# Shared-expert tiles run two batches behind the adapters, experts run as full and half tiles with weights on chip

## The edit

The kernel is one pipeline of steps. In step s the adapter of batch s and the shared tile of batch s-2 run on all engines; the normalised rows are split into f16 halves, and a transposing DMA turns them for PE. Ranks are worked out in five groups of batches, and the scatters follow each group. The 39 tiles of 256 rows become 25 of 256 and 21 of 128 rows, 16 full ones first. Expert weights are read from HBM twice, once for their size and once to be split, and then stay in SBUF, all eight experts; they are split in an order of size guessed after batch 14, one unit per full tile. PE addresses them through a register that holds the expert's rank. Expert rows come from HBM by transposing DMAs. GELU works in place in PSUM, and ScalarE also makes most high halves. The reciprocal root is made on POOL by three Newton steps.

```diff
-NF = 2 * B * S // TS
-NX = NF - 1 + NE
-FULL = (2 * B * S - NE * (TS - 1)) // TS
-SLOTS = NX * TS
...
+FULLS = -(-(ROWS - NE * (TS - 1)) // TS)
+HALVES = (ROWS - FULLS * TS + NE * (P - 1)) // P
...
+LEAD = 16
+KINDS = "s" * B + "f" * LEAD + "hhf" * (FULLS - LEAD) + "h" * (HALVES - 2 * (FULLS - LEAD))
-FE = B
-
+LAG = 2
+STEPS = NK + LAG + 2
+EARLY = 3
+
+GROUPS = [(0, 4), (4, 8), (8, 12), (12, 14), (14, 16)]
...
+def split_tick(v):
+    return (-4, -2)[v] if v < 2 else 4 * (v - 2) + 1
+
+
+def split_units(k, c):
+    return [v for v in range(NV) if 4 * (k - B) + c == split_tick(v)] if k < B + LEAD else []
...
+        wall = sb("wall", [P, NE * 4096], F32)
...
+        xT = sb("xT", [P, XSLOTS, 4, TS], F16)
...
+            def turn_rows(b):
+                sp.wait_ge(v_row, b + 1)
+                if b >= XSLOTS:
+                    sp.wait_ge(p_h, 4 * (b - XSLOTS + 1))
+                    sp.wait_ge(p_lg, b - XSLOTS + 1)
+                for j in range(2):
+                    sp.dma_start_transpose(xT[:, b % XSLOTS, :, j * P:(j + 1) * P],
+                                           xr[:, 2 * b + j, 0:2 * D]).then_inc(d_xt[b % XSLOTS], 16)
...
+            def load_rows(k):
+                n = k - B
+                rows = P * blocks(k)
...
+                sp.dma_start_transpose(xT[:, k % XSLOTS, :, 0:rows], xs_h[bass.ds(r, rows), 0:2 * D]).then_inc(d_xt[k % XSLOTS], 16)
...
+            def root(b):
+                r = rs[:, b % 2, :, :]
+                pool.wait_ge(v_mv, b + 1)
+                pool.tensor_scalar(r[:, 2, :], r[:, 0, :], -0.5, None, ALU.mult).then_inc(q_own, 1)
+                next(own)
+                for it in range(3):
+                    pool.tensor_tensor(r[:, 3, :], r[:, 1, :], r[:, 1, :], ALU.mult).then_inc(q_own, 1)
+                    pool.wait_ge(q_own, next(own))
+                    pool.tensor_tensor(r[:, 3, :], r[:, 3, :], r[:, 2, :], ALU.mult).then_inc(q_own, 1)
+                    pool.wait_ge(q_own, next(own))
...
+            def scatters(s):
+                count = 0
+                while todo and s >= GROUPS[0][1] + LAG and 2 * todo[0][0] + todo[0][1] < limit and (s >= B or count < 4):
+                    scatter(*todo.pop(0))
+                    count += 1
...
+            def unit_high(v):
+                r, m = v // 2, v % 2
+                wait_staged(act, NU + v)
+                act.wait_ge(v_usc, v + 1)
...
+                act.activation(we[:, r, m, 0, :], stage[:, v % 2, :], ACT.Copy, scale=usc[:, v % 2:v % 2 + 1]).then_inc(a_high, 1)
...
+            def gelu(k, c):
+                for i in range(512 // w):
+                    ch = c * (512 // w) + i
+                    t = act.activation(G[f % 4][:, i * w:(i + 1) * w], G[f % 4][:, i * w:(i + 1) * w],
+                                       ACT.Gelu_apprx_tanh, bias=pr[:, ch:ch + 1], scale=pr[:, 8:9])
...
+                    act.activation(hh[:, f % 8, :], G[f % 4][:, :], ACT.Copy, scale=pr[:, 9:10]).then_inc(a_hh, 1)
...
+            def statistics(b):
...
+                dve.tensor_tensor(BK[:, :], BK[:, :], yb[b % 2], ALU.add).then_inc(v_y, 1)
...
+            def low_rows(b):
+                dve.wait_ge(a_hi, b + 1)
+                dve.scalar_tensor_tensor(xr[:, 2 * b:2 * b + 2, D:2 * D], xl[b % 3].rearrange("p (j d) -> p j d", j=2), XS,
+                                         xr[:, 2 * b:2 * b + 2, 0:D], ALU.mult, ALU.subtract).then_inc(v_row, 1)
...
+            def guess():
...
+            def full_tables():
...
+            def half_tables():
...
+                dve.scalar_tensor_tensor(hl[:, f % 8, :], G[f % 4][:, :], pr[:, 9:10], hh[:, f % 8, :],
+                                         ALU.mult, ALU.subtract).then_inc(v_low, 1)
...
+            for s in range(STEPS):
+                k = s - LAG
+                if 0 <= k - 2 < NK:
+                    evacuate(k - 2)
...
+                if half:
+                    splits(0)
+                if s < B:
+                    statistics(s)
+                if s == 0:
+                    constants()
+                if half == 2:
+                    splits(1)
+                if s < B:
+                    centre(s)
+                if s < 2:
+                    unit_scale(s)
+                for u in sum_units(s):
+                    unit_scale(u)
+                if half == 2:
+                    splits(2)
+                if s < B:
+                    normalise(s)
+                if half:
+                    splits(2 * half - 1)
+                if B <= k + 1 < NK:
+                    select(k + 1)
+                if s == 0:
+                    gate()
+                if 0 <= k < B:
+                    top_two(k)
+                for g in group_at(k):
+                    choices(g)
+                if s < B:
+                    low_rows(s)
+                if s < 2:
+                    shared_low(s)
+                for g in group_at(k):
+                    weights(g)
...
+            def weights_of(k):
+                if KINDS[k] == "s":
+                    return [[wsh[:, m, h, :] for h in range(2)] for m in range(2)]
+                if k - B < EARLY:
+                    return [[we[:, 0, m, h, :] for h in range(2)] for m in range(2)]
+                return [[we[:, bass.ds(slot[k], 1), m, h, :].rearrange("p a n -> p (a n)") for h in range(2)] for m in range(2)]
...
+            def gemm1(k, c):
+                xh, xo = halves(k)
+                W = weights_of(k)[0]
+                f = first_fill(k) + c
+                per = 8 // fills(k)
+                w = 512 // per
+                if f >= 4:
+                    pe.wait_ge(v_low, f - 3)
+                for i in range(per):
+                    ch = c * per + i
+                    terms = [(q, h, v) for q in range(2) for h, v in ((0, xh), (0, xo), (1, xh))]
+                    for n, (q, h, v) in enumerate(terms):
+                        t = pe.matmul(G[f % 4][:, i * w:(i + 1) * w], W[h][:, q * 1024 + ch * P:q * 1024 + (ch + 1) * P],
+                                      v[:, q, 0:w], start=n == 0, stop=n == 5)
+                t.then_inc(p_h, 1)
+
+            def gemm2(k):
+                W = weights_of(k)[1]
...
             for s in range(STEPS):
+                k = s - LAG
+                if s < B:
+                    down(s)
+                half = fills(k) // 2 if 0 <= k < NK else 0
+                if half:
+                    ready(k)
+                for c in range(half):
+                    gemm1(k, c)
+                if s < B:
+                    up(s)
+                if s == 0:
+                    constants()
+                    unit_bound(0)
+                if s == 1:
+                    unit_bound(1)
+                for u in sum_units(s):
+                    unit_bound(u)
+                for c in range(half, 2 * half):
+                    gemm1(k, c)
+                if 0 <= k < B:
+                    logits(k)
+                if 0 <= k - 1 < NK:
                     gemm2(k - 1)
+                for g in group_at(k):
+                    ranks(g)
```

More of the change, by code:

```diff
@@ L35 @@
+NK = len(KINDS)
+LAG = 2
+STEPS = NK + LAG + 2
+EARLY = 3
+GROUPS = [(0, 4), (4, 8), (8, 12), (12, 14), (14, 16)]
+NG = len(GROUPS)
+GUESS = 3
 UNITS = [(NE, 0), (NE, 1)] + [(e, m) for e in range(NE) for m in range(2)]
 NU = len(UNITS)
[L37 to L50, removed]
@@ L53, in evacuated, with fills, first_fill, high_on_act @@
-def evacuated(k):
-    return sum(KINDS[i] == KINDS[k] for i in range(k + 1))
+NV = 2 * NE
+XSLOTS, ASLOTS, MSLOTS = 6, 10, 8
+def fills(k):
+    return 2 if KINDS[k] == "h" else 4
+def first_fill(k):
+    return sum(fills(i) for i in range(k))
+OWNER = [k for k in range(NK) for _ in range(fills(k))]
+def high_on_act(f):
+    k = OWNER[f]
+    c = f - first_fill(k)
+    if KINDS[k] == "s":
+        return True
+    return c != fills(k) - 1
+def act_highs(f):
+    return sum(high_on_act(i) for i in range(f + 1))
@@ new lines, in blocks, with added, biased, turned @@
+def blocks(k):
+    return 1 if KINDS[k] == "h" else 2
+def added(n):
+    return 16 * sum(blocks(B + i) for i in range(n))
+def biased(n):
+    return sum(blocks(B + i) for i in range(n))
+def turned(k):
+    return sum(32 if KINDS[i] == "s" else 16 for i in range(k + 1) if i % XSLOTS == k % XSLOTS)
+def table_index(k):
+    same = sum(KINDS[i] == KINDS[k] for i in range(B, k))
+    return same if KINDS[k] == "f" else FULLS + same
+def abs_step(u):
+    return u if u < 4 else {4: 3, 5: 4, 6: 4}.get(u, u - 2)
@@ new lines, in abs_units, with sum_units, last_sum, group_at @@
+def abs_units(s):
+    return [u for u in range(2, NU) if abs_step(u) == s]
+def sum_units(s):
+    return [u for u in range(2, NU) if abs_step(u) + 1 == s]
+def last_sum(u):
+    return u if u < 2 else sum_units(abs_step(u) + 1)[-1]
+def split_tick(v):
+    return (-4, -2)[v] if v < 2 else 4 * (v - 2) + 1
+def split_units(k, c):
```

(284 more changed lines are left out.)

1149 lines of the change are left out of this document (503 added, 646 removed).

## What the kernel has to compute

```python
# per batch b, p = itok[b]
z = relu(x @ down_w[p] + down_b[p])
y = x + z @ up_w[p] + up_b[p]
xl = layernorm(y, eps=1e-5) * ln_g[p] + ln_b[p]
# per token
probs = softmax(xl @ gate_w + gate_b)
v, idx = top_k(probs, 2);  v = v / (sum(v) + 1e-9)
mlp = lambda t, e: gelu(t @ w1[e] + b1[e]) @ w2[e] + b2[e]
out = x + xl + mlp(xl, shared) + sum_q v[q] * mlp(xl, idx[q])
```

## Where the time went without the edit

| | |
|---|---|
| time, median of 3 (lowest, highest) | 816.21 us (813.05, 816.68) |
| the profiled execution, span from first to last instruction | 807.0 us |
| PE busy in the span | 706.4 us (88%) |
| DVE, ACT, POOL busy | 550.9, 358.1, 349.1 us |
| mean granted TensorE clock | 0.896 |
| read from and written to HBM | 135.56 MB, 43.77 MB |

### Profiler output for the unedited kernel

One profiled execution on the slowest core, in us unless ns is written; L12 is line 12 of the kernel. 1 busy time (PEld: TensorE's weight loads), 2 busy tenths in 40 slices (PEclk: granted clock), 3 DMA queues, 4 the chain that ended last, 5 costly groups with the idle time before them and its releaser, 6 DMA issues.

```text
span 807.0 us, 16381 instructions
## 1 busy us (share of the span) xinstructions
PE 706.4 (88%) x5800; PEld 621.0 (77%) x5800; DVE 550.9 (68%) x1294; ACT 358.1 (44%) x619; POOL 349.1 (43%) x278
## 2 busy tenths in 40 slices
PE   1638495852999999999999999999999999999995
PEld 0427374742888888888899999988999989999984
DVE  2678979786688788756666666666666666666662
ACT  1332232331777788744343444433444433344430
POOL 2143535411788880000544444544444544454454
PEclk9855555557899999999999999999999999999998
DMA  8868736030589995293888898889988989977750
GB/s 290 296 199 267 263 98 236 19 105 7 166 280 294 292 313 219 107 313 121 256 246 255 255 251 250 261 231 269 265 253 236 269 257 247 261 246 235 234 184 7
DMA packets 79763, 178.58 MB, mean 221 GB/s; under 512 B 15938, under 2 KB 56642, under 8 KB 67266
## 3 DMA queue, kind: packets, MB, share of 16 engines
q1 hardware_dynamic: 63490, 154.52, 58.7%
q0 software_dynamic: 14304, 16.93, 10.3%
q10 hardware_dynamic: 1888, 6.09, 2.0%
HBM read 135.56 MB, written 43.77 MB: 222 GB/s over the span
## 4 chain that ended last, share of the span: by engine, by line
PE 72%; DVE 4%; DMA 3%; issue 2%; ACT 1%; POOL 0%; POOLq 0%; ACTq 0%; DVEq 0%; SPq 0%
PE H L1031 34%; PE Y L1062 34%; DMA out_y<-ereg,xl 2%; PE T L1049 2%; DMA xl<-xs_sorted 1%; PE H L992 1%; POOL out_y L469 0%; PE Y L971 0%; PE T L954 0%; PE T L982 0%; ACT hl L542 0%; DVE wreg L803 0%; POOLq L60 0%; PE H L962 0%; DVE wreg L714 0%
## 5 line engine op out<-in xcount | busy, mean ns | idle before, releaser
L579 ACT ACTIVATE hf<-H,prm_t 128x256 f32<-128x256 f32 x312 | 159.3, 561 | 241.4 <-PE H L1031 241.4
L1031 PE MATMUL H<-ereg,wreg 128*128 128x256 f16 x1872 | 210.7, 273 | 1.6 <-DVE ereg L885 1.6
L1062 PE MATMUL Y<-wreg,hh 128*128 128x256 f16 x1248 | 206.4, 273 | 0.0
L1031 PEld LDWEIGHTS H<-ereg,wreg 128*128 128x128 f16 x1872 | 183.1, 98 | 23.0 <-DVE ereg L885 1.8
L469 POOL DMA_INDIRECT out_y<-ereg,xl x78 | 126.2, 1618 | 115.7 <-DVE ereg L900 92.0
L1062 PE MATMUL Y<-wreg,hl 128*128 128x256 f16 x624 | 170.1, 273 | 0.0
L461 POOL TENSOR_SCALAR xl<-ereg,wsel 128x256 f32<-128x256 f32 x78 | 72.5, 934 | 185.4 <-DVE wsel L915 176.3
L1062 PEld LDWEIGHTS Y<-wreg,hh 128*128 128x128 f16 x1248 | 122.1, 98 | 13.7
L878 DVE TENSOR_SCALAR hh<-hf,prm_t 128x512 f16<-128x512 f32 x156 | 76.9, 493 | 66.9 <-ACT hf L579 63.6
L880 DVE SCALAR_TENSOR_TENSOR hl<-hf,prm_t,hh 128x512 f16<-128x512 f32 x156 | 117.3, 752 | 5.6
L452 POOL DMA_INDIRECT xs_sorted<-xl,pos x64 | 84.1, 1314 | 42.7 <-DVE pos L852 23.5
(11 more groups left out here) (166 smaller groups left out, 830.1 us busy)
## 6 DMA issues: line engine op xcount, KB each, us to landing
wreg<-w_split SPq DMA_DIRECT2D x78, 1024.0 KB, 6.7
w_split<-wreg SPq DMA_DIRECT2D x13, 1024.0 KB, 10.0
xl<-xs_sorted SPq DMA_DIRECT2D x39, 260.0 KB, 4.5
ereg<-in_w SPq DMA_DIRECT2D x8, 1024.0 KB, 6.4
stage<-in_w SPq DMA_DIRECT2D x8, 1024.0 KB, 6.8
wreg<-in_vecs SPq DMA_DIRECT2D x16, 384.0 KB, 4.8
ereg<-in_b SPq DMA_DIRECT2D x39, 128.0 KB, 5.5
wreg<-in_wpack SPq DMA_DIRECT2D x16, 256.5 KB, 5.3
```

Source lines behind the costliest of these rows:

```text
L579: act.activation(hf[:, c, half * 256:(half + 1) * 256], H[c][:, half * 256:(half + 1) * 256], ACT.Gelu_apprx_tanh, bias=pr[:, ch:ch + 1], ...
L1031: t = pe.matmul(H[c][:, half * 256:(half + 1) * 256], W[0][h][:, q * 1024 + col:q * 1024 + col + P], v[:, q * 256:(q + 1) * 256], start=i ...
L1062: t = pe.matmul(Y[k % 2][:, j * D:(j + 1) * D], hx[:, k % 2, ch * 256 + j * P:ch * 256 + (j + 1) * P], W[1][h][:, ch * D:(ch + 1) * D], st ...
```

## Measured

The edit saved 14.4% of the run time.

The kernel takes 698.75 us (median of 4, 697.51 to 699.57) against 816.44 us of the kernel before (median of 4, 813.05 to 825.45); the ratio is 0.856, with a 95% interval of 0.852 to 0.860. The span of the profiled execution is 697.8 us against 807.0.

A forecast was written before the change was run, and what follows sets the result against it. The prediction took chains to bound the adapter stage and PE to set the expert stage's pace. It summed joint steps 240, start 35, full tiles 262, half tiles 136 and stage change with end 30 to 703 us, range 640 to 790 us.

The forecast's parts named there:

- An adapter and a shared tile share a step of 15 us, with PE at 13 us and VectorE about as full; 16 steps take 240 us: Joint adapter and shared-tile stage: PE and DVE each about 13 us, DVE also waiting for POOL's root; 16 steps, 240 us.
- chains: Adapter stage before the change: PE 69% busy at a clock of 0.55, no engine full, so its dependent chains bound it.
- Two steps and the loads ahead of the tiles take 35 us: Start of the kernel: two steps and the loads ahead of the 16 joint steps add 35 us.
- A full expert tile takes 10.5 us: Expert stage: a full tile loses its turn on PE, from 10.9 to 10.5 us; 25 take 262 us.
- The change of stage and the end take 30 us: Passage between stages and the kernel's end: together 30 us of the sum.
- A half tile takes 6.5 us, its H matmuls between 2.6 and 5.3 us: Expert stage: half the Y matmuls (2.6 us), 48 H matmuls with halved columns; 21 half tiles take 136 us.
- Weight reloads vanish, but they were hidden: Expert stage: weights are no longer reloaded, but the reloads were hidden, so no time was counted for them.
- The strongest way to the other side: Last 43 tiles: register address work adds 0.055 us to each of 3624 matmuls, about 900 us in all; slower given 0.11.

## Afterwards

### Why the prediction was right: the shared tiles ran in the time that PE idled

The main cause is the overlap of the shared tiles with the adapters. With nearly all of the 16 shared tiles left out, the changed kernel took 686.0 us in place of 698.75, so these tiles, 168 us of matmuls by themselves (16 at the 10.48 us of a full tile), cost 13 us there. With the overlap taken away and all work kept, it took 857.4 us: over the same adapters and tiles PE waited 142 us for the adapters in place of 10, and its matmuls were 30 us longer, at a granted clock of 0.76 of full speed in place of 0.97. In the two traces, the time to the first expert tile fell from 365.4 to 267.2 us, and the experts' from 441.6 to 430.6.

Point by point:

- *An adapter and a shared tile share a step of 15 us, with PE at 13 us and VectorE about as full; 16 steps take 240 us.* The 16 steps took 230.2 us, 14.4 each; the four steps in which PE never waits take 12.73 us, and VectorE is busy 180.1 us, 11.3 a step. The step was a little too long, but its reading is right: the adapters leave room for a whole tile. Why they do was said only as "chains": with nearly all of the tiles left out they take 13.7 us a step, almost the whole step, at a granted clock of 0.57, and the chain of waits is then the engines' own steps one behind the other, with transfers at 5% of it. So two paces lie close together in the joint step: PE's 12.73 us and the adapters'.
- *Two steps and the loads ahead of the tiles take 35 us.* The first shared tile started at 37.0 us.
- *A full expert tile takes 10.5 us.* Undisturbed ones took 10.48, against 10.92 before; the difference is the turn of the rows on PE, 4 of 100 matmuls at 0.109 us, now done by the DMA. That is 17 us over the 39 tiles of before. But the first 16 took 186.8 us, 11.7 each, 19 us more than 16 at 10.48.
- *The change of stage and the end take 30 us.* These 19 us are the change of stage, and 19.9 us passed from the last tile's start to the end, 13.5 more than a half tile: together 32.6 us. The largest piece of the 19 us, 8.1 us ahead of the tile that starts at 298.9 us, can be followed in the trace. VectorE spent 282.7 to 290.2 us on small operations for the table of the full tiles; only then came its add that empties the PSUM buffer of the last shared tile, and by the program PE's next Y matmuls wait for that add. PE sat idle 5.35 us, until 291.0 us, and these 48 matmuls then took 8.0 us in place of 5.2, the first 5 us of them at a granted clock of 0.50. In the same way 6 us of arithmetic on the table of the half tiles stand ahead of the tile that starts at 323.5 us, 3.6 us late. No run took these tables away, so this cause is read and not shown.
- *A half tile takes 6.5 us, its H matmuls between 2.6 and 5.3 us.* It took 6.4, and its H matmuls 3.7. With half tiles replaced by 14 full ones the kernel took 713.1 us, so they gave 14.4 us.
- *Weight reloads vanish, but they were hidden.* HBM reads fell by 75 MB, and the DMA share in the expert stage from 0.79 to 0.34 in its second part; the undisturbed full tile moved by no more than the turn. With the half tiles replaced by full ones the experts took 445.4 us, against 441.6 before with as many tiles, so 75 MB less to read brought no gain that shows there.
- *The strongest way to the other side: register addresses make each of 3624 matmuls half as long again, 200 us more.* This mechanism is real, but the step that sized it was wrong. With fixed addresses the kernel took 677.8 us, so it costs 21 us, and all of it in the 21 half tiles, whose 48 H matmuls of 128 columns took 3.7 us and take 2.7 with fixed addresses; the prediction had charged every matmul of 43 tiles. PE's queue carries two register instructions of 46 ns to three H matmuls; at 256 columns they are hidden (10.48 us a tile either way), at 128 columns they are not.

The 109 us between the spans are so 98 ahead of the experts, where the overlap is what the runs show, and 11 from the experts: 17 from the turn and 14 from the half tiles, less 19 at the change of stage; these three sum to 12, a microsecond more than the difference of the two stages.

Section "Back-to-back issue gap" of the Trainium skill's page "TensorE: Matmul & The Clock Gate" gives about 81 ns for a matmul of 128 columns in a stream with a weight load each; by that the 3.7 us of 48 matmuls (77 ns) would be the weight loads' doing. The run with fixed addresses differs: the same stream, weight loads included, took 56 ns each. That is what the section "Wait — 56ns, not 53.3ns?" of the same page of the Trainium skill measures for back-to-back matmuls of 128 columns (55.6 ns). The measurement decides, and the rest was register work.

### What to carry to other kernels

A stage with no full engine is room for another stage's work: look for the one that is full on PE elsewhere and run the two a fixed lag apart, and price the pair by the longer of the two, not by their sum (here 14.4 us a step, for adapters of 13.7 us and 12.7 us of matmuls). Price an address in a register by the length of the instruction that must hide it (here nothing at 256 columns, 1 us per 48 matmuls at 128); keep narrow matmuls on fixed addresses where the choice is there. And when bytes vanish from a stage that PE fills, expect nothing from it.

### What the runs showed that was not expected

- With nearly all of the shared tiles left out, the adapters with the weights' sums and the scatters take 13.7 us a batch at a granted clock of 0.57, while those of the kernel before followed one another every 8.8 us on average (their second matmul, first to last). The chain of waits holds work now that the kernel before did mostly in other places or in another way: ScalarE's pass over the weights is 10.9% of it, the scatters 6.9%, and four rows of POOL's root 14%. That it is slower alone for this reason is read from the trace; no run took one of these out. The shared tiles pay part of their own way: with them the granted clock is 0.97, and an f32 matmul of the adapter 408 ns in place of 653.
- A transposing DMA of 128 rows of 512 f16 from SBUF took 3.0 us from issue to landing, and those of 128 or 256 rows from HBM 3.2 us, as the list of the changed kernel's DMA issues has it (medians):

```profile
b2t<-in_b SPq DMA_DIRECT2D x46, 128.0 KB, 3.1
...
xT<-xs_sorted SPq DMA_TRANSPOSE x46, 3.2
xT<-wall SPq DMA_TRANSPOSE x32, 3.0
```

The load of 128 KB beside them, one row sent to 128 partitions, took 3.1 us. The Trainium skill's page "Advanced Engine Details and Errata", section "X-Bar Transpose (TRN2)", says that such transposes "are as fast as regular DMAs"; as far as the latency of single transfers goes, these rows agree.
